# Loading the second mixture's expert weights from SyncE inside the recurrence instead of from ScalarE at the end of the first mixture

### What does this kernel compute?

```python
x = x + gat(layernorm(x), adj)          # 8-head graph attention, edge embedding, ELU
x = x + moe0(layernorm(x))              # 16 experts, hidden 256, top 2, silu(h1) * h2
x = x + gru_gnn(layernorm(x), adj)      # 3 steps of: m = h @ weight[i]; aggr = A^T m; h = GRU(aggr, h)
# the second mixture: E = 8 experts, D = 128, H = 512, top 2
for e in range(E):
    h = jax.nn.gelu(xf @ W1[e] + b1[e], approximate=False)
    out = out + w_dense[:, e:e + 1] * (h @ W2[e] + b2[e])
```

### What was edited?

ScalarE's five transfers (`v1` whole, `v2` in four) go, with the wait ahead of them. SyncE loads the same data in eight transfers of 512 KB, four behind the two fetches of each of the recurrence's steps 0 and 1: two that hold two experts of `v1` each and two that hold a 128-row part of `v2` for all experts. The count that mixture 1 waits for follows.

```diff
@@ SyncE @@
             def recurrence(R, N, C, L):
                 if N:
                     fetch(N[0])
                     fetch(N[1])
+                if N and isinstance(N[0].u, int) and 1 <= N[0].u <= 2:
+                    some_weights(N[0].u - 1)
+
+            def some_weights(half):
+
+                for e in (4 * half, 4 * half + 2):
+                    sp.dma_start(v1_sb[:, e:e + 2, :], v1[e:e + 2].rearrange("e d h -> d e h")).then_inc(c_weights1, 16)
+                for c in (2 * half, 2 * half + 1):
+                    sp.dma_start(v2_sb[:, :, c, :], v2[:, c * P:(c + 1) * P, :].rearrange("e k o -> k e o")).then_inc(
+                        c_weights1, 16)
@@ ScalarE @@
             mixture(0)
-            act.wait_ge(tiles[0]["yp"], T0)
-            act.dma_start(v1_sb, v1.rearrange("e d h -> d e h")).then_inc(c_weights1, 16)
-            for c in range(H1 // P):
-                act.dma_start(v2_sb[:, :, c, :], v2[:, c * P:(c + 1) * P, :].rearrange("e k o -> k e o")).then_inc(
-                    c_weights1, 16)
             recurrence_steps(act, recurrence)
@@ constants @@
-WEIGHTS1 = 16 * (1 + H1 // P)
+WEIGHTS1 = 16 * (E1 // 2 + H1 // P)
```

### What did one profiled run look like?

How to read it: one execution, slowest core, us unless ns; L and a number is a source line. 1 busy time by engine, 2 the same in 40 slices (tenths; PEclk the granted TensorE clock), 3 DMA queues, 4 the chain that set the end, 5 groups by cost and what they waited for, 6 DMA issues and landing times.

```text
span 1523.9 us, 38764 instructions
## 1 busy us (share of the span) xinstructions
PE 1290.6 (85%) x9478; PEld 1031.1 (68%) x9479; DVE 993.3 (65%) x3339; ACT 784.4 (51%) x1853; POOL 739.0 (48%) x914
## 2 busy tenths in 40 slices
PE   3999999999997889997599999999940999999920
PEld 1777777777776789997356655565530999999920
DVE  3567787877867766775368888888763444444445
ACT  2566666666654433443356566565520555555510
POOL 3126656566566676665001564445655354554410
PEclk9999999999997999999799999999975999999965
DMA  4501111110002233333300111110001222222246
GB/s 132 182 15 48 34 47 35 35 49 32 18 27 65 72 103 99 98 88 125 99 28 30 42 57 36 48 43 28 29 28 44 61 68 66 66 68 65 66 147 199
DMA packets 117583, 100.02 MB, mean 66 GB/s; under 512 B 16736, under 2 KB 106368, under 8 KB 117504
## 3 DMA queue, kind: packets, MB, share of 16 engines
q1 hardware_dynamic: 86288, 49.20, 11.7%
q0 software_dynamic: 17568, 37.31, 7.4%
q10 hardware_dynamic: 13648, 12.58, 2.6%
HBM read 55.95 MB, written 43.09 MB: 65 GB/s over the span
## 4 chain that ended last, share of the span: by engine, by line
PE 56%; DVE 13%; issue 9%; POOL 8%; ACT 6%; DMA 5%; SPq 1%; DVEq 1%; ACTq 0%; POOLq 0%
PE ring L1024 11%; PE heads L1035 10%; PE small L1024 4%; POOL rows L697 3%; DMA wide<-pairs 3%; PE heads L873 3%; PE ring L1097 2%; PE ring L1099 2%; PE ring L1098 2%; PE heads L1069 2%; PE small L1092 2%; PE tp L1014 2%; PE heads L1083 2%; PE ring L1075 2%; PE ring L1078 2%
## 5 line engine op out<-in xcount | busy, mean ns | idle before, releaser
L740 POOL DMA_INDIRECT pairs<-wide,x_tile x280 | 276.4, 987 | 220.9 <-DVE wide L1815 138.0
L697 POOL DMA_INDIRECT rows<-yg,slot_u x256 | 259.1, 1012 | 103.3 <-issue 64.0
L1024 PE MATMUL ring<-wide 128*128 128x128 f32 x1680 | 233.9, 283 | 5.2 <-DVE wide L1790 3.5
L1035 PE MATMUL heads<-w_sb,wide 128*128 x1664 | 232.3, 276 | 0.7 <-DVE wide L1813 0.4
L1024 PEld LDWEIGHTS ring<-wide 128*128 128x128 f32 x1680 | 208.0, 195 | 13.8 <-issue 6.1
L1790 DVE COPY wide<-w_sb 128x512 f32 x280 | 122.2, 436 | 138.0 <-PE ring L1024 66.5
L1035 PEld LDWEIGHTS heads<-w_sb,wide 128*128 128x128 f32 x1664 | 209.0, 193 | 1.2 <-issue 1.1
L1329 ACT ACTIVATE wide<-ring,c_cols 128x128 f32<-128x128 f32 x408 | 116.4, 369 | 89.2 <-PE ring L1024 87.2
L873 PE MATMUL heads<-values_all,wide 128*128 128x128 f32 x1024 | 143.2, 283 | 0.1
L873 PEld LDWEIGHTS heads<-values_all,wide 128*128 128x128 f32 x1024 | 126.0, 194 | 0.3 <-issue 0.3
L836 PE MATMUL ring<-sel,s_parts 80*128 80x128 bf16 x1024 | 123.6, 221 | 0.0
(11 more groups left out here) (262 smaller groups left out, 2783.3 us busy)
## 6 DMA issues: line engine op xcount, KB each, us to landing
x_tile<-rows SPq DMA_DIRECT2D x280, 66.0 KB
wide<-pairs SPq DMA_DIRECT2D x16, 512.0 KB, 4.0
wide<-pairs ACTq DMA_DIRECT2D x16, 512.0 KB, 4.4
pairs<-wide,x_tile POOLq DMA_INDIRECT x280
xs<-in_x_dram SPq DMA_DIRECT2D x16, 256.0 KB, 3.0
adj_in<-in_adj_dram SPq DMA_DIRECT2D x16, 256.0 KB, 3.3
w_sb<-in_L_ffn_w_dram SPq DMA_DIRECT2D x2, 2048.0 KB, 13.3
rows<-yg,slot_u POOLq DMA_INDIRECT x256, 2.3
```

Source lines behind the costliest of these rows:

```text
L697: pool.indirect_dma_start(rows[layer], bass.IndirectOffsetOnAxis(ap=slot_u[:, G.b, q, k:k + 1], axis=0), yg[:, G.b, q, k, :], None).then_i ...
L740: pool.indirect_dma_start(results[k], bass.IndirectOffsetOnAxis(ap=x_tile[:, a.m, D:D + 1].bitcast(U32), axis=0), y_tiles[k][:, a.m % Y_BU ...
L1024: ins = pe.matmul(bank[:, c * P:(c + 1) * P], w_nows[k][:, a.m % W_BUFS[k], c * P:(c + 1) * P], xT_tile[:, a.m % 4, :], start=True, stop=True)
L1035: ins = pe.matmul(bank, hidTs[k][:, a.m % 4, c * P:(c + 1) * P], w_out[:, bass.ds(e, 1), c, :], start=(c == 0), stop=(c == C - 1))
```

### How fast was the old version?

| | |
|---|---|
| Time, median of 3 | 1525.78 us (1524.64 to 1527.54) |
| Profiled execution: its own time | 1525.74 us |
| Profiled execution: span | 1523.9 us |
| TensorE matmul busy | 1290.6 us, 85% of the span |
| VectorE busy | 993.3 us, 65% |
| ScalarE busy | 784.4 us, 51% |
| GpSimd busy | 739.0 us, 48% |
| DMA | 100.02 MB, mean 66 GB/s |

### What did the forecast say?

Only transfers were taken to set the time between first mixture and recurrence. Scatter 4.06 plus fetch 3.52 us (7.6 us) and 0.5 us of the gap, nothing charged for the moved load: 1525.8 - 8.1 = 1517.7 us; range 1514.5 to 1521.0.

### Faster or slower?

Change in run time: -0.4%.

The kernel takes 1519.95 us after the change (median of 5 runs, 1517.51 to 1520.94) against 1525.5 us before (5 runs): ratio 0.996, 95% interval 0.9949 to 0.9972, that is 4.3 to 7.8 us less; the medians differ by 5.55 us. The profiled execution took 1520.44 us, with a span of 1518.6 us. The busy times hardly move.

What follows compares the result with a forecast made beforehand.

Steps and rivals of the forecast that it cites:

- scatter and fetch fall to what they take undisturbed: End of first mixture: last scatter falls from 6.30 to 2.24 us, fetch behind it from 7.40 to 3.88 us, 7.6 us in all.
- the load costs nothing inside the recurrence: Recurrence's first two steps: two sets of 2 MB, about 6 us each, queued behind the fetches, were charged nothing.
- the quiet stretch behind TensorE's start: Stretch after 748 us, DMA at 1 to 2 GB/s and TensorE busy throughout, cited for charging the added sets nothing.
- the fetch's excess: First fetch after the last scatter, start of the recurrence: 7.40 - 3.88 = 3.52 us to be gained without the weights.
- half a microsecond for the gap: GpSimd's 2.11 us gap before the scatter at the first mixture's end: some may go too, counted as 0.5 us.
- TensorE's clock falls and recovers as before: Transition to the recurrence: TensorE's idle stretch remains, only shorter, so its clock still falls to 0.50 and recovers.
- The stated way to slower: Recurrence: each set delays a transfer then waited for, about 6 us twice; 4.4 us lost, 1530.2 us; chance of slower 0.02.

### Why was the prediction right, and what was mis-sized?

**The main cause.** The gain comes from taking 4 MB of weight transfers out of the way of two small transfers on the critical path. At the end of the first mixture the last result scatter and then the first fetch of its results stand alone on the path, while all compute engines wait. With the weights under way, the two took 6.30 + 7.40 us in one trace of the kernel before and 6.50 + 5.93 us in another, with the DMA engines at 359 to 366 GB/s in the second; after the change they take 2.23 + 3.92 us. With the load left out entirely the kernel took 1519.91 us, with it moved 1519.95 us; split in eight but left at the old place 1524.6 us. With only half of it left at the old place the scatter took 4.43 us, the fetch 3.89 us and the kernel 1522.04 us. Whether SyncE would have disturbed the two steps less than ScalarE at the old place was not tried; moving the load behind them already reaches the time of a kernel without it.

The Trainium skill says the same of the engines in its page "DMA: Bandwidth & Descriptors", section "Issuing engines are not separate DMA queues": transfers started by different engines run on the same DMA engines and interleave. The traces agree: ScalarE's weights stretched GpSimd's scatter from 2.23 to 6.30 us and SyncE's fetch from 3.92 to 7.40 us.

**Right: scatter and fetch fall to what they take undisturbed.** The prediction took 2.24 and 3.88 us from the end of the second mixture, where the same two steps run with no load beside them. After the change they took 2.23 and 3.92 us. The same two steps elsewhere in the trace priced both to within 0.04 us.

**Right: the load costs nothing inside the recurrence.** The prediction charged nothing for the two sets of 2 MB behind the fetches. From VectorE's first combination of the fetched pairs to the end of the span it took 792.4 us with the load there and 792.8 us without any load. The first set did not fall into the quiet stretch behind TensorE's start from which the prediction argued, but right onto that start (issued from 733.06 us, first matmuls at 733.70 us); nothing shows that it cost anything there either. While the second set of weights ran, with the DMA engines at 0.89 of their time, TensorE was busy for 8.87 of 9 us, as in the same stretch before the change with DMA at 0.18.

**Mis-sized: the fetch's excess.** The prediction set 7.40 - 3.88 = 3.52 us for it, from one trace. In a second trace of the same kernel the fetch took 5.93 us, an excess of about 2 us, and 6.02 us with the load split in eight. By that second trace the terms of scatter and fetch give 6.50 + 5.93 - 2.23 - 3.92 = 6.3 us; the prediction had 7.6 us. Measured were 5.55 us by the medians and 6.1 us by the ratio of 0.996 (0.004 x 1525.5 us). The interval of 4.3 to 7.8 us does not decide between 6.3 and 7.6 us; the forecast sum of 8.1 us (with 0.5 us for the gap below) lies outside it.

**Wrong: half a microsecond for the gap.** GpSimd's gap of 2.11 us ahead of the last two scatters was expected to give 0.5 us back. It was 2.10 us after the change, with DMA at 39 GB/s in that stretch, 2.10 us with the load left out and 2.10 us with half of it there: it does not hang on the load. What it is stays open. Together the two terms make up 1.8 us of the 2.0 to 2.6 us by which the forecast was too large.

**Not explained: about 1 us elsewhere.** From the first combination to the end of the span it took 791.4 and 791.6 us in the two traces of the kernel before, and 792.4 to 792.9 us in all four changed kernels. That would take from the gain too, but it isn't the new place of the load: with the load left out it was 792.8 us, with eight transfers at the old place 792.9 us. With one or two traces of each it may be chance.

**Right: TensorE's clock falls and recovers as before.** TensorE still idled 18.2 us, instead of 25.7 us in one trace of the kernel before and 24.5 us in the other, and its granted clock was 0.50 (the lower of its two levels, 1.2 GHz) when the recurrence began. From its first matmuls to the second group's first message matmuls (m = h @ weight), a stretch that begins at the lower clock, it took 11.17 and 11.77 us in the two traces of the kernel before, 11.64 us after, 11.17 us with the load left out, and 12.02 us with half of it at the old place. The longest of these has no weights under way in that stretch, so the differences of up to 0.9 us are in no order by load; they were not traced further.

**The stated way to slower did not come.** It was that a set of weights delays a transfer that the recurrence then waits for. Neither the time from the first combination to the end, with and without the load, nor TensorE's busy time beside the second set shows it.

### What carries over to other kernels?

A large prefetch is cheapest where small transfers on the critical path are not. Before placing one at a stage's end because its buffer comes free there, look in the chain of waits for the last store and the first fetch: if they stand alone on the path, issue the prefetch behind them. The price of those steps when undisturbed could here be read from another place of the same trace; the price when disturbed varied from trace to trace (5.9 to 7.4 us for one fetch), so take it from more than one.

### What was not expected of the hardware?

The issue of transfers can hold the issuing engine for long. These are ScalarE's issues of weights (start us, us) in the repeated trace of the kernel before, with eight transfers at the old place, and with half of the load there:

```profile
716.45 10.39 ACTq L1427 DMA_DIRECT2D w_sb<-in_L_ffn_W_dram  x4
...
715.90 2.00 ACTq L1426 DMA_DIRECT2D w_sb<-in_L_ffn_W_dram  x4
717.93 8.02 ACTq L1428 DMA_DIRECT2D w_sb<-in_L_ffn_W_dram  x4
...
713.76 0.96 ACTq L1436 DMA_DIRECT2D w_sb<-in_L_ffn_W_dram  x2
714.75 1.13 ACTq L1438 DMA_DIRECT2D w_sb<-in_L_ffn_W_dram  x2
```

Four transfers (2 MB) behind 2 MB already issued took 10.39 and 8.02 us to issue; four with nothing of the kind ahead of them took 2.00 us, and 2.09 us in all (0.96 + 1.13 us). At the transition ScalarE was not wanted in that time, so it cost nothing there; issuing the load from ScalarE inside the recurrence was not tried.
